# A new order of the pieces on every engine in a feed-forward, RWKV, feed-forward block

**Profiler page.** One profiled execution on the slowest core, in us unless ns is written; L12 is line 12 of the kernel. 1 busy time (PEld: TensorE's weight loads), 2 busy tenths in 40 slices (PEclk: granted clock), 3 DMA queues, 4 the chain that ended last, 5 costly groups with the idle time before them and its releaser, 6 DMA issues. The chain is left out here.

```text
span 410.6 us, 7550 instructions
## 1 busy us (share of the span) xinstructions
PE 376.8 (92%) x2644; PEld 349.8 (85%) x2644; DVE 328.1 (80%) x586; ACT 285.9 (70%) x514; POOL 206.4 (50%) x284
## 2 busy tenths in 40 slices
PE   0287899998989999999999999999999999999996
PEld 0165788688988989999999999999999999999995
DVE  3999999635789989988989998998998999673422
ACT  5999997945686874874777686586497496536322
POOL 5400000596844563394567649539547555835333
PEclk9999999999999999999999999999999999999999
DMA  7910001120000000000000000000000000000000
GB/s 204 290 47 1 2 0 66 64 77 3 2 0 2 0 2 1 2 2 0 2 26 2 2 26 2 2 26 2 0 15 15 0 2 26 2 2 26 2 27 26
DMA packets 10245, 10.21 MB, mean 25 GB/s; under 512 B 1456, under 2 KB 8800, under 8 KB 10208
## 3 DMA queue, kind: packets, MB, share of 16 engines
q1 hardware_dynamic: 10208, 9.74, 7.5%
HBM read 7.64 MB, written 2.10 MB: 24 GB/s over the span
## 5 line engine op out<-in xcount | busy, mean ns | idle before, releaser
L1768 POOL TENSOR_TENSOR hid_lo<-hval,hid_hi 128x512 fp32r<-128x512 f32 x56 | 75.1, 1347 | 45.6 <-ACT hid_hi L734 45.5
L397 PE MATMUL gu<-z_hi,w_gu_hi 128*128 128x256 f32 (+1 forms) x264 | 68.0, 289 | 2.4 <-issue 1.2
L397 PE MATMUL gu<-z_hi,w_gu_lo 128*128 128x256 f32 (+1 forms) x264 | 65.1, 278 | 0.0
L734 ACT CAST hid_hi<-hval 128x512 fp32r<-128x512 f32 x68 | 41.8, 618 | 30.1 <-DVE hval L1250 21.2
L397 PEld LDWEIGHTS gu<-z_hi,w_gu_hi 128*128 128x128 f32 (+1 forms) x264 | 49.3, 187 | 3.4 <-issue 1.6
L744 ACT ACTIVATE leaf<-bits,lutb,lutd 128x512 f32<-128x512 int32 (+1 forms) x69 | 48.7, 776 | 3.4 <-DVE bits L1161 3.3
L397 PEld LDWEIGHTS gu<-z_hi,w_gu_lo 128*128 128x128 f32 (+1 forms) x264 | 49.3, 187 | 0.3
L397 PE MATMUL gu<-z_lo,w_gu_hi 128*128 128x256 f32 (+1 forms) x264 | 44.2, 278 | 0.1
L397 PEld LDWEIGHTS gu<-z_lo,w_gu_hi 128*128 128x128 f32 (+1 forms) x264 | 36.3, 187 | 0.3 <-DVE z_lo L1154 0.3
L397 PE MATMUL gu<-cmk_hi,w_ck_hi 128*128 128x256 f32 x128 | 35.1, 307 | 0.0
L1260 DVE TENSOR_TENSOR hval<-sil,gu 128x512 f32<-128x512 f32 x32 | 21.6, 678 | 13.9 <-POOL hid_lo L1768 9.9
(11 more groups left out here) (197 smaller groups left out, 1144.6 us busy)
## 6 DMA issues: line engine op xcount, KB each, us to landing
out<-xs SPq DMA_DIRECT2D x8, 256.0 KB, 2.1
w_sq<-in_square SPq DMA_DIRECT2D x5, 256.0 KB, 4.0
xs<-in_x SPq DMA_DIRECT2D x2, 512.0 KB, 4.9
xs<-in_x SPq DMA_DIRECT2D x4, 256.0 KB, 5.4
raw_ck<-in_wck SPq DMA_DIRECT2D x2, 512.0 KB, 4.3
raw_cv<-in_wcv SPq DMA_DIRECT2D x4, 256.0 KB, 3.6
idx_gu<-in_gate SPq DMA_DIRECT2D x5, 128.0 KB, 3.7
idx_gu<-in_up SPq DMA_DIRECT2D x5, 128.0 KB, 4.8
```

What stands on the lines that cost most here:

```text
L397: mm = pe.matmul(o, l, m, start=first, stop=last, skip_group_check=True)
L734: return act.copy(dst, src)
L1768: pool.tensor_tensor(hid[1][:, hid_pair(tile)], whole, hid[0][:, hid_pair(tile)].bitcast(F32), ALU.subtract).then_inc(lo_of(stage, p, 1)[0 ...
```

**Starting point.**

| what | value |
|---|---|
| median of three runs | 412.42 us |
| the profiled execution's own time | 412.37 us |
| its span in the profile | 410.6 us |
| TensorE matmul busy | 376.8 us (92%) |
| VectorE busy | 328.1 us (80%) |
| ScalarE busy | 285.9 us (70%) |
| GpSimd busy | 206.4 us (50%) |

**Task.**

```python
def ffn(x):                               # 256 -> 688 -> 256, weights lut[idx]
    h = silu(x @ lut[gate_idx].T) * (x @ lut[up_idx].T)
    return h @ lut[down_idx].T

def attn(x):                              # RWKV block: time mix, then channel mix
    xn = layer_norm(x, ln1_w, ln1_b); xx = time_shift(xn)
    k, v, r = ((xn*m + xx*(1-m)) @ W.T for m, W in ((tmk, Wk), (tmv, Wv), (tmr, Wr)))
    x = x + (sigmoid(r) * wkv(time_decay, time_first, k, v)) @ Wo.T   # a scan over tokens
    xn2 = layer_norm(x, ln2_w, ln2_b); xx2 = time_shift(xn2)
    h = square(relu((xn2*cmk + xx2*(1-cmk)) @ Wck.T))                 # 256 -> 1024
    return x + sigmoid((xn2*cmr + xx2*(1-cmr)) @ Wcr.T) * (h @ Wcv.T)

x = x + 0.5 * ffn(layernorm(x))
x = x + attn(layernorm(x))
x = x + 0.5 * ffn(layernorm(x))
```

**Patch.** The pieces themselves are untouched: no operation, wait or buffer is altered. The lists that call them are permuted on all four computing engines, in the opening, in the ramp, in the steady iteration and in the last two iterations. The core of it:

```diff
 TensorE, steady(it)
                 time_mix(b, 0)
+                time_mix(b, 1)
                 transposes(2, c, z12_tok, (a_xn2, c + 1))
                 down(1, d, it)
-                time_mix(b, 1)
+                time_mix(b, 2)
+                transposes(3, f, z03_tok, (v_zl[3], f + 1))
                 ck(c, 0, it)
-                time_mix(b, 2)
                 ck(c, 1, it)
-                transposes(3, f, z03_tok, (v_zl[3], f + 1))
                 ck(c, 2, it)
                 ck(c, 3, it)
 TensorE, opening
             early_transposes(0)
+            early_gate_up(0, 0)
             early_transposes(1)
-            early_gate_up(0, 0)
             early_gate_up(0, 1)
-            early_gate_up(1, 0)
             early_down(0, 0)
             early_down(0, 1)
+            early_gate_up(1, 0)
             early_gate_up(1, 1)
...
 TensorE, ramp
             gate_up(("A", 0), 1, -2)
+            gate_up(("A", 1), 1, -2)
             time_mix(0, 0)
-            gate_up(("A", 1), 1, -2)
             gate_up(("A", 2), 1, -2)
...
             time_mix(1, 1)
+            gate_up(("A", 0), 3, 0)
+            transposes(1, 2, z12_tok, (a_xn1, 3))
+            gate_up(("A", 1), 3, 0)
             time_mix(1, 2)
-            transposes(1, 2, z12_tok, (a_xn1, 3))
-            gate_up(("A", 0), 3, 0)
-            gate_up(("A", 1), 3, 0)
             gate_up(("A", 2), 3, 0)
...
 ScalarE, opening
             leaves_of(1, (7, 6))
-            early_normalise(0)
             leaves_of(1, (5, 4))
             leaves_of(1, (3, 2))
+            early_normalise(0)
+            leaves_of(1, (1, 0))
+            weight_hi(0)
             early_z_hi(0)
+            leaves_of(2, (7, 6))
+            leaves_of(2, (5, 4))
             early_z_hi(1)
-            leaves_of(1, (1, 0))
             early_normalise(1)
-            leaves_of(2, (7, 6))
-            weight_hi(0)
-            leaves_of(2, (5, 4))
-            early_z_hi(2)
             leaves_of(2, (3, 2))
             leaves_of(2, (1, 0))
+            leaves_of(3, (7, 6))
+            early_silu(0, 0)
+            early_z_hi(2)
+            weight_hi(1)
             early_z_hi(3)
...
 VectorE, opening
             bit(1)
+            choose(0, 0)
+            bit(2)
+            choose(0, 1)
+            choose(0, 2)
+            take_mask(1, 0)
             early_stats(1)
-            choose(0, 0)
-            choose(0, 1)
             early_z_lo(0)
...
 ScalarE, steady(it)
                 wkv_exps(b, 0)
+                normalise(3, f, z03_tok, xs[:, f], [(p_t[0], min(a, LATE)), (p_t[3], f)])
                 cmk_hi(c)
                 wkv_exps(b, 1)
-                normalise(3, f, z03_tok, xs[:, f], [(p_t[0], min(a, LATE)), (p_t[3], f)])
                 relu(c, 0, it)
+                relu(c, 1, it)
                 sigmoid_exp(b)
-                relu(c, 1, it)
-                z_hi(3, f, IP * min(a, LATE))
                 hidden_hi(("M", 0), c, [(p_dn[0], min(a, LATE)), (p_cv, c)])
                 relu(c, 2, it)
+                z_hi(3, f, IP * min(a, LATE))
...
 VectorE, steady(it)
                 third(f)
+                third_stats(f)
                 wkv_state(b)
                 channel_dx(c)
                 cmix_whole(c, 0)
                 cmix_whole(c, 1)
-                third_stats(f)
+                wkv_scans(b, 0)
                 cmk_lo(c)
+                wkv_scans(b, 1)
                 last(d)
-                wkv_scans(b, 0)
-                wkv_scans(b, 1)
                 wkv_new(b)
+                wkv_old(b)
...
 GpSimd, steady(it)
+                rsqrt(3, f)
                 both(c)
-                rsqrt(3, f)
                 denominator(b)
                 normed(b)
                 hidden_lo(("M", 0), c)
+                rsqrt_double(b + 1)
                 hidden_lo(("M", 1), c)
-                rsqrt_double(b + 1)
```

More of the change, by code:

```diff
@@ L598, in _ @@
             early_down(1, 0)
+            early_gate_up(2, 0)
+            early_gate_up(2, 1)
             early_down(1, 1)
-            early_gate_up(2, 0)
             early_down(1, 2)
-            early_gate_up(2, 1)
+            early_gate_up(3, 0)
             early_down(1, 3)
-            early_gate_up(3, 0)
             early_gate_up(3, 1)
@@ L611, in _ @@
             early_down(3, 0)
+            early_down(3, 1)
             early_gate_up(4, 1)
-            early_down(3, 1)
-            early_gate_up(5, 0)
             early_down(3, 2)
             early_down(3, 3)
+            early_gate_up(5, 0)
             early_gate_up(5, 1)
@@ L640, in _ @@
             down(0, 1, -1)
+            transposes(1, 1, z12_tok, (a_xn1, 2))
             gate_up(("A", 0), 2, -1)
             gate_up(("A", 1), 2, -1)
-            transposes(1, 1, z12_tok, (a_xn1, 2))
             gate_up(("A", 2), 2, -1)
+            transposes(0, 3, z03_tok, (v_zl[0], 4))
             att_out(0)
-            transposes(0, 3, z03_tok, (v_zl[0], 4))
             time_mix(1, 0)
@@ L663, in _ @@
             ck(0, 2, 1)
-            time_mix(2, 1)
             ck(0, 3, 1)
             cv(0, 0)
+            time_mix(2, 1)
+            ck(1, 0, 2)
             cv(0, 1)
             cv(0, 2)
-            ck(1, 0, 2)
             cv(0, 3)
@@ L673, in _ @@
             ck(1, 2, 2)
+            ck(1, 3, 2)
+            transposes(3, 0, z03_tok, (v_zl[3], 1))
             cr(1)
-            transposes(3, 0, z03_tok, (v_zl[3], 1))
-            ck(1, 3, 2)
             gate_up(("C", 0), 0, 2)
-            gate_up(("C", 1), 0, 2)
             transposes(1, 3, z12_tok, (a_xn1, 4))
-            gate_up(("C", 2), 0, 2)
             cv(1, 0)
-            att_out(2)
             cv(1, 1)
             cv(1, 2)
+            gate_up(("C", 1), 0, 2)
+            att_out(2)
+            gate_up(("C", 2), 0, 2)
             cv(1, 3)
@@ L691, in _ @@
             transposes(2, 6, z12_tok, (a_xn2, 7))
+            time_mix(7, 1)
+            time_mix(7, 2)
             down(1, 4, 7)
+            ck(6, 0, 7)
+            ck(6, 1, 7)
             transposes(3, 5, z03_tok, (v_zl[3], 6))
[L694 to L697, removed]
+            cr(6)
             ck(6, 2, 7)
-            cr(6)
             ck(6, 3, 7)
@@ L703, in _ @@
             att_out(7)
-            gate_up(("C", 1), 5, 7)
-            gate_up(("C", 2), 5, 7)
-            transposes(2, 7, z12_tok, (a_xn2, 8))
             cv(6, 1)
             cv(6, 2)
+            gate_up(("C", 1), 5, 7)
+            transposes(2, 7, z12_tok, (a_xn2, 8))
+            gate_up(("C", 2), 5, 7)
             cv(6, 3)
@@ L712, in _ @@
             ck(7, 1, 8)
+            ck(7, 2, 8)
             cr(7)
-            ck(7, 2, 8)
+            transposes(3, 6, z03_tok, (v_zl[3], 7))
             ck(7, 3, 8)
@@ L717, in _ @@
             cv(7, 1)
-            transposes(3, 6, z03_tok, (v_zl[3], 7))
             cv(7, 2)
@@ L962, in _ @@
             leaves_of(4, (5, 4))
+            early_silu(0, 1)
             leaves_of(4, (3, 2))
             leaves_of(4, (1, 0))
-            weight_hi(3)
             early_silu(1, 0)
             leaves_of(5, (7, 6))
+            weight_hi(3)
             early_silu(1, 1)
@@ L989, in _ @@
             leaves_of(8, (3, 2))
+            weight_hi(7)
             early_silu(4, 0)
-            weight_hi(7)
             leaves_of(8, (1, 0))
@@ L994, in _ @@
             early_silu(5, 0)
+            weight_hi(8)
             split_late_raws(0, 1)
-            act.activation(warm[:], mhalf[:, 0:TT], ACT.Exp)
[L997 to L1001, removed]
+            split_late_raws(1, 2)
+            down_hi(0)
+            early_silu(5, 1)
+            down_hi(1)
+            normalise(0, 0, z03_tok, xs[:, EARLY + 0], [(p_t[0], 0)])
+            act.activation(warm[:], mhalf[:, 0:TT], ACT.Exp)
+            split_late_raws(2, 3)
+            z_hi(0, 0, 0)
             down_hi(2)
[L1003 to L1006, removed]
             silu(("A", 0), 0, -3)
             normalise(0, 1, z03_tok, xs[:, EARLY + 1], [(p_t[0], 1)])
+            normalise(1, 0, z12_tok, xs[:, 0], [(p_t[2], -1)])
             hidden_hi(("A", 0), 0, [(p1_dn, EARLY * KI), (p_dn[0], 0)])
+            silu(("A", 1), 0, -3)
             split_late_raws(3, 4)
-            silu(("A", 1), 0, -3)
+            tail_lo()
             silu(("A", 2), 0, -3)
+            z_hi(0, 1, 0)
             hidden_hi(("A", 1), 0, [(p1_dn, EARLY * KI), (p_dn[0], 0)])
-            z_hi(0, 1, 0)
+            split_late_raws(4, 5)
             hidden_hi(("A", 2), 0, [(p1_dn, EARLY * KI), (p_dn[0], 0)])
-            normalise(1, 0, z12_tok, xs[:, 0], [(p_t[2], -1)])
             affine(1, 0, xn1, v_cy1, a_cy1, a_xn1, "ln1_w", "ln1_b", [(v_xm, 0)])
-            split_late_raws(4, 5)
+            silu(("A", 0), 1, -2)
+            normalise(1, 1, z12_tok, xs[:, 1], [(p_t[2], 0)])
             split_late_raws(5, 6)
-            silu(("A", 0), 1, -2)
-            hidden_hi(("A", 0), 1, [(p1_dn, EARLY * KI), (p_dn[0], 1)])
```

(232 more changed lines are left out.)

68 lines of the change are left out of this document (24 added, 44 removed).

**Outcome.** Run time stayed within half a per cent, down by 0.37%.

The changed kernel takes 410.97 us (median of 20 runs, 410.12 to 412.49) against 412.47 us before (20 runs, 412.09 to 413.68). The ratio is 0.9963 with a 95% interval of 0.9955 to 0.9971: 1.5 us faster. The profiled execution took 411.72 us, with a span of 409.9 us, against 412.37 and 410.6 us before. So the two traces differ by 0.7 us only, less than half of what the medians differ by; the profiled execution is one of seven that had a lower clock than the rest (see the end of this document).

The account below looks back on a forecast made before the run. The prediction took TensorE to bound the kernel once the weights are decoded. Its sum was 412.4 - 0 (opening) - 1.2 (ramp) = 411.2 us, with 408.5 to 415.0 us eight times in ten.

Parts of the forecast that it names:

- The steady iterations have none to give.: Steady iterations: TensorE, busy for all 20.00 us from 185 to 205 us, leaves no idle time for a new order to win.
- The ramp gives 1.2 us back.: Ramp, 103 to 164 us: ready work put before waiting work wins back half of TensorE's 2.3 us idle, 1.2 us.
- The opening comes out even.: Decode at the start: an earlier first weight cast against later normalisation and casts, balance zero, give or take 2 us.
- The tail keeps its chain.: After 390 us: the chain stays as it was; no term in the sum.
- The rival: Steady iterations: late normalisation holds up transposes now before channel-key tiles, 1.08 us each, 4.3 in four; 415.5 us; slower: 0.34.

**Why the size came out and the place did not.**

The main cause of the 1.5 us is the place of one VectorE piece in the steady iteration: the 0.68 us residual of the last feed-forward stood ahead of the state scans (the running sums of the time mix) that GpSimd waits for. With that piece alone moved behind the scans the kernel took 410.70 us against 412.22 (ratio 0.9961), as much as the whole change (0.9963), and its four steady iterations took 131.41 us against 131.42 in the changed kernel and 132.33 before. That the changed kernel loses its gain with this piece alone put back was not tried; so the piece is shown to be enough, and not that no other of the new moves could stand in for it.

How it works: VectorE's scans release GpSimd's denominator, after which GpSimd makes the low splits, and VectorE's third squared relu waits for the first of them, because its buffer comes free there. After the splits GpSimd makes the scale and shift of the next time mix's normalisation, and TensorE's transposes wait for that. Before, VectorE worked or waited for GpSimd almost without a break (waits from 198 to 331 us: 7.0 us for GpSimd, 1.1 us for TensorE), and from the second iteration on this path set the pace: 32.99, 33.11 and 33.39 us. With the scans earlier the normalisation ends 0.33 us (one piece moved) or 0.84 us (whole change) before TensorE comes to it, and every iteration takes 32.85 or 32.86 us. That gave 0.91 us of the 1.5; the rest of the span after the iterations gave about 0.3 us more. Where the remaining 0.3 us between the medians come from is not shown.

- **"The steady iterations have none to give."** This is the step of the forecast that failed: they gave 0.91 us, the largest part of the gain that the traces show. It rested on TensorE being busy for all 20.00 us from 185 to 205 us. That stretch lies in the ramp and in the first steady iteration, which took 32.84 us; the fourth took 33.39. And in the 33 us from 297 us on, TensorE still showed 32.67 us of busy time. The Trainium skill ("Perfetto Trace Analysis", section "Identifying the Most-Contended Engine") says that matmul busy time is not a good measure of how near a kernel is to its limit, since pipelined instructions look smaller in the trace. The trace agrees that it misleads: from 264 to 297 us TensorE showed 32.96 of 33 us busy while the iteration took 33.11, 0.26 more than the 32.85 of TensorE's own work. Its weight loads showed more of the loss, 31.67 us there and 31.38 from 297 to 330 us, against 31.86 in the changed kernel. The time between two starts of the same piece shows it directly.
- **The ramp gives 1.2 us back.** This term, half of TensorE's idle time from 103 to 164 us, missed too: that idle time went from 2.3 to 2.6 us. From the end of the early stage to the first steady iteration the changed kernel took 113.67 us against 114.08. With the opening as before, the new ramp took 114.29 and 114.38 us in two traces, and the old one 113.81 to 114.15 in seven, so the new ramp by itself won nothing. With the new ramp alone the kernel was slower (414.49 against 412.86 us): VectorE came out of the ramp 1.3 us later, and the first of the old iterations took 33.96 us.
- **The opening comes out even.** The first weight cast did move forward, from 21.49 to 17.20 us, and TensorE then waited 5.6 us for casts of transposed inputs, against 0.2 before, as the forecast had feared. In the profiled execution the opening lost 0.9 us, within the 2 us allowed; in the trace of the kernel with the new opening alone it ended 0.8 us earlier than before. Without the new opening the change takes 411.51 us, with it 410.97 in another set of runs, and the ratios' intervals overlap; nothing shows that it matters.
- **The tail keeps its chain.** This is correct from 390 us on: the last two down projections wait 0.43 and 0.76 us, as before (0.42 and 0.76).
- **The rival: the transposes of the last feed-forward, now ahead of the channel-key tiles, hold TensorE up, for 4.3 us over four iterations.** They did not. VectorE's statistics and GpSimd's scale for them moved forward as well, and TensorE shows no wait from 198 to 363 us: it is busy for all 165.00 us, and every steady iteration takes 32.85 or 32.86 us.

So 411.2 us was near 410.97 by luck: a 1.2 us gain was looked for in one stage, and about as much came from others.

**What to carry to other kernels.**

An engine that is never idle in a loop is not proof that it sets the pace: compare the distance between equal pieces over several iterations, and see which engine never waits for the others. In such a loop, run first what another engine waits for, and put work that only has to be done some time (here a residual) behind it; here one piece was worth as much as about two hundred moved lines. Orders of several engines belong together: lists mixed from two sound orders cost up to 15 us here (427.80 against 413.11 us).

**What the hardware showed.**

**The clock fell in the opening.** From 31 to 41 us the changed kernel's profile shows a granted clock of 0.66, after a stretch of 11 us in which TensorE was busy for 7.11 us. Before the change it was busy for 9.12 us of that stretch, and the clock stayed at 1.00. In stretches of 2 us from 31 us on the changed kernel's clock reads 0.82, 0.50, 0.50, 0.50 and 0.97, so it fell from its upper level (2.4 GHz) to its lower one (1.2 GHz) for most of the 10 us. The kernel with the new opening alone runs the same early lists, was busy for 7.63 of the 11 us, and was granted more:

```profile
31.00:41.00 10.00, 9.25 (x35) 7.28 (x34) 9.79 (x17) 10.00 (x16) 0.00 (x0) 0.83 0.00 1
```

Its early stage ended at 83.48 us, that of the changed kernel at 85.19; 0.6 us of this difference was there at the first normalisation already (13.22 against 13.83 us), before the clock fell. With the opening as before and the rest new, TensorE was busy for 8.61 of the 11 us, and the clock stayed at 1.00. Over the 20 executions of the changed kernel, the seven with a mean clock of 0.989 took 411.50 to 412.49 us, and the other thirteen 410.12 to 411.37.

**VectorE and GpSimd slow each other.** GpSimd's add on 128x2 elements (L1748) took 0.64 us in the kernel before, while VectorE added two tensors in SBUF (L1307). It took 0.19 us in the changed kernel, while VectorE multiplied one tensor in SBUF by one in PSUM (L1260):

```profile
316.91 0.64 POOL L1748 TENSOR_TENSOR veps<-veps,eps 128x2 f32<-128x2 f32 x1
315.53 0.19 POOL L1748 TENSOR_TENSOR veps<-veps,eps 128x2 f32<-128x2 f32 x1
```

VectorE's product of two tensors in SBUF (L1303) took 1.10 us in the kernel before, beside a low split of GpSimd, and 0.73 us in the changed kernel, beside the end of the denominator (L1801); there GpSimd paid, with 1.63 us instead of 1.29. The Trainium skill ("GPSIMD Engine Reference", section "Key points") says that GpSimd shares its SBUF interfaces with VectorE and contends with instructions of two SBUF inputs; these pairs agree. This contention is not what the change removed: with the residual alone moved, L1303 still took 1.10 us and L1748 0.64, and the whole gain was there. It fits the run in which two VectorE pieces were moved into its wait and the kernel took 412.55 us against 413.11, a difference within the noise: 3.2 us of waits went, 3.3 us of busy time came, and GpSimd's splits came later.
